# A decoder block with routed experts on one core: the last five token steps in an order of their own, zero rows written from earlier counts, and five products that nobody reads

## The chip, the core and the metric

The kernel runs on one core of a Trainium2 chip. A core has TensorE (PE, matrix products), VectorE (DVE), ScalarE (ACT), GpSimd (POOL) and SyncE (SP, here only a queue that issues transfers). Each engine takes its instructions strictly in the order of its own program, and engines wait for one another at semaphores. The metric is the device time of one execution in microseconds.

## The reference

4096 tokens of 256 numbers pass through three parts, each with a layer norm ahead and a residual behind:

```python
x = x + _L0_attn_ref(_layernorm(x), ...)    # retention, 4 heads, sequences of 64, gate mish(x @ wg)
x = x + _L0_xattn_ref(_layernorm(x), ctx, ctx, ...)   # per token: softmax over 16 x 16 head pairs
x = x + _L0_ffn_ref(_layernorm(x), ...)     # 16 experts, top 4, plus a shared feed-forward

top_w, top_i = jax.lax.top_k(softmax(x @ w_gate.T), 4)
routed = sum over the 4 chosen e of top_w * ((silu(x @ wg[e]) * (x @ wu[e])) @ wd[e])
shared = silu(x @ sg) * (x @ su) @ sd
```

All of it is float32.

## The kernel before, in words

**Token part.** The tokens are 32 tiles of 128. One step of the program works on five tiles at once, each in another stage: `T[0]` the newest (first norm, its product with the retention weights), `T[1]` retention, `T[2]` residual 1 and queries, `T[3]` the cross attention, `T[4]` router, shared feed-forward and the scatter. Tile t is in stage s in step t + s, so there are 36 steps, of which the last four have fewer and fewer tiles. The order of work in a step is written out by hand for each engine in its function `step`, and `steps` runs it: some steps peeled, the middle ones in a loop. A call such as `at(T[3], values, 0)` is skipped where the stage has no tile.

Cross attention is the costly stage. For each quarter q of the heads VectorE makes products (`q_prod`, tile `prod`) and sums them (`q_sum`); `soft_max` and `soft_sub` (tile `score_sub`) prepare the exponential, `soft_exp` on ScalarE makes `prob`; GpSimd multiplies `prob` with the values (`values`, tile `av`), and VectorE sums that (`a_sum`, tile `attn`), divides (`a_norm`) and, after TensorE's `cross_out`, adds residual 2. Then come the norm's steps on ScalarE, its bias on GpSimd (`ln_shift`, tile `ln_bias`), `ln3_out` on ScalarE (tile `row`), `logits` on TensorE, `route_exp`, the choice of four experts on VectorE, and `ranks` on TensorE, which counts how many rows each expert has had so far. `rows_pick` and `rows_out` give the four row numbers `row_u` of each token, and `scatter` writes the tile's rows to four places of `expert_rows` in HBM, on GpSimd's queue. `shared_in` (weights `w_sg`, `w_su`), `shared_silu`, `shared_mul` (tile `sh_a`), `shared_out` and `residual3` (tile `x3`) are the shared feed-forward, which SyncE stores with `store_x3`.

**Zero rows.** In `expert_rows` each expert has a region, filled from its start. The last tile of 128 rows of an expert is only partly filled, and the rest must be zero rows with a harmless token number. So once the counts of tile 30 are known, `tails` (VectorE) casts them to `tail_i`, and 2 x 128 zero rows (tile `padding`) are written for each expert behind its count, 8 on SyncE's queue (`fill_tails`), 8 on ScalarE's (`tails`). GpSimd scatters tile 31 only once they have landed (`fill_out`), since that scatter may write over them.

**Between the parts.** VectorE turns the last counts into a table of 144 tiles of rows: which expert, which row to start at (lines 1326 to 1354; TensorE helps with one product, line 997, `past_it`). `tab_out` says that it is ready. GpSimd then adds the pad token's zeros four times, one after the other (line 540, `pad_token`), to start four semaphores.

**Expert part.** For each of the 144 tiles: SyncE loads the rows (`load_rows`), TensorE turns them (line 1009), multiplies up (1019), turns (1027), multiplies down (1034); ScalarE and VectorE work between, and GpSimd adds the result to the output rows (line 531, an accumulating indirect transfer). Eight results can wait for GpSimd. An add waits for all adds of the expert before, and the first four wait for one another.

In the program's listing below, `T[0]` to `T[4]` are the tiles of a step. In the rows of the trace buffer numbers are left out, so tile `x` stands for `x1`, `x2` and `x3`, and `row` for `row3`.

## Time and profile before

| | |
|---|---|
| median of 3 runs | 1160.25 us (1159.81 to 1160.55) |
| profiled execution, its own time | 1158.26 us |
| its span | 1156.5 us |
| TensorE busy | 1023.3 us, 88% |
| GpSimd busy | 808.5 us, 70% |
| VectorE busy | 798.5 us, 69% |
| ScalarE busy | 749.1 us, 65% |

The span is what the profiler saw from the first to the last instruction; 1.8 us of the execution's own time lie around it. Times in rows are microseconds from the start of the span. Token steps fill the span to about 772 us, the expert part begins at 783. The page's slices show the place of the change: in slices of 28.9 us TensorE is at 9 tenths up to the 24th, then at 6, 5 and 3, then at 8 and 9 to the end. "Idle" of an engine is followed by the instruction that ended it; "issue" is time for which the profile shows no cause. A line number can be that of a helper.

### The profile page before, as it was taken

Reading aid. Unit: us, or ns where it says so; the run is one execution under the profiler, and the core shown is the slowest. Engines: PE = TensorE matmul, PEld = TensorE weight load, DVE = VectorE, ACT = ScalarE, POOL = GpSimd, SP = SyncE. Lnnn points to the kernel's source line nnn. Section 1 sums busy time; section 2 is a strip of 40 time slices with the busy share of each in tenths; the row PEclk is TensorE's granted clock in tenths of the full one; section 3 lists DMA queues with packets and bytes.
Section 4 is the critical chain, followed back from the end, with each engine's and each line's share of the span. In section 5 each row is a group of like instructions: output and inputs, shape, how many; then the busy total and the mean of one; then the engine's idle time right before and its main releaser. Section 6 shows DMA issues by size and latency. Waiting matters only on the chain. (4 is left out here: it accounts for less than half of the span.)

```text
span 1156.5 us, 26297 instructions
## 1 busy us (share of the span) xinstructions
PE 1023.3 (88%) x5474; PEld 762.3 (66%) x5474; DVE 798.5 (69%) x1924; ACT 749.1 (65%) x2546; POOL 808.5 (70%) x672
## 2 busy tenths in 40 slices
PE   4879999999999999999999996538999999999996
PEld 3646666666666666666666664426777777777775
DVE  4489989989989989989989988622333333333332
ACT  3578888888888788788788786223444444444443
POOL 1178788788788788788788787723676656656665
PEclk9799999999999999999999998668999999999998
DMA  6111211211211221111121121354676667667675
GB/s 214 39 34 58 84 49 56 79 53 56 72 59 56 66 65 56 63 68 56 60 71 56 57 86 43 102 144 88 107 119 113 113 104 114 111 104 115 104 114 74
DMA packets 83209, 94.97 MB, mean 82 GB/s; under 512 B 13043, under 2 KB 74451, under 8 KB 83158
## 3 DMA queue, kind: packets, MB, share of 16 engines
q0 software_dynamic: 27456, 37.31, 18.8%
q1 hardware_dynamic: 53094, 53.45, 15.9%
q10 hardware_dynamic: 2608, 3.55, 1.2%
q8 instruction: 30, 0.49, 0.2%
q14 instruction: 21, 0.17, 0.1%
HBM read 45.94 MB, written 48.32 MB: 82 GB/s over the span
## 5 line engine op out<-in xcount | busy, mean ns | idle before, releaser
L467 POOL TENSOR_TENSOR av<-prob,kv 128x1024 f32<-128x1024 f32 x128 | 362.4, 2854 | 0.5 <-ACT prob L698 0.4
L492 POOL DMA_INDIRECT expert_rows<-row,row_u x128 | 128.7, 1006 | 110.1 <-DVE row_u L1268 86.3
L1019 PE MATMUL bank<-w_gu,prod 128*128 x576 | 197.2, 465 | 1.3 <-ACT prod L764 1.1
L1365 DVE COPY av<-bank 88x256 f32<-88x256 f32 x144 | 60.6, 421 | 157.9 <-PE bank L1027 157.3
L1170 DVE TENSOR_REDUCE attn<-av 128x64 f32<-128x1024 f32 x128 | 155.4, 1214 | 12.3 <-POOL av L467 9.1
L531 POOL DMA_INDIRECT out_x<-av,token x72 | 111.1, 1543 | 70.4 <-DVE weight L1375 23.0
L1136 DVE TENSOR_TENSOR prod<-bank,kv 128x1024 f32<-128x1024 f32 x128 | 150.1, 1215 | 4.4 <-ACT kv L558 4.3
L1142 DVE TENSOR_REDUCE bank<-prod 128x64 f32<-128x1024 f32 x128 | 153.2, 1219 | 0.0
L1034 PE MATMUL bank<-w_d,av 88*128 x576 | 148.1, 379 | 0.0
L1019 PEld LDWEIGHTS bank<-w_gu,prod 128*128 128x128 f32 x576 | 110.1, 192 | 41.3 <-issue 3.5
L769 ACT ACTIVATE prod<-bank 128x176 f32<-128x176 f32 x144 | 45.7, 317 | 102.5 <-PE bank L1019 101.8
L1034 PEld LDWEIGHTS bank<-w_d,av 88*128 88x128 f32 x576 | 97.9, 190 | 7.9
L531 POOL DMA_INDIRECT out_x<-att_t,token x36 | 55.5, 1543 | 38.9 <-issue 13.8
L531 POOL DMA_INDIRECT out_x<-ret_terms,token x36 | 55.5, 1543 | 27.8 <-ACT av L776 6.9
L1009 PEld LDWEIGHTS bank<-ident,prod 128*128 128x128 f32 x288 | 41.0, 143 | 45.9 <-issue 30.9
L1374 DVE CAST token<-prod 128x1 uint32<-128x1 f32 x144 | 22.2, 154 | 70.1 <-issue 50.8
L776 ACT ACTIVATE av<-bank,weight 128x256 f32<-128x256 f32 x72 | 34.1, 473 | 52.2 <-PE bank L1034 51.5
L647 ACT ACTIVATE gvar_log<-gvar,small 128x4 f32<-128x4 f32 x32 | 9.5, 298 | 89.5 <-DVE gvar L1217 89.5
L846 PE MATMUL bank<-xT,w_qk 128*128 128x128 f32 x512 | 66.1, 283 | 0.0
L846 PEld LDWEIGHTS bank<-xT,w_qk 128*128 128x128 f32 x512 | 60.5, 194 | 3.5
L1009 PE MATMUL bank<-ident,prod 128*128 128x128 f32 x288 | 55.8, 276 | 7.4 <-DMA prod<-expert_rows 7.4
L764 ACT ACTIVATE prod<-bank 128x256 f32<-128x256 f32 x144 | 55.2, 383 | 9.5 <-PE bank L1009 9.2
(175 smaller groups left out, 2405.4 us busy)
## 6 DMA issues: line engine op xcount, KB each, us to landing
prod<-expert_rows SPq DMA_DIRECT2D x144, 136.5 KB
w_gu<-in_w_gu SPq DMA_DIRECT2D x16, 352.0 KB
xin<-in_x SPq DMA_DIRECT2D x32, 128.0 KB, 3.0
ctx_t<-in_ctx_t SPq DMA_DIRECT2D x32, 128.0 KB
xres<-in_x SPq DMA_DIRECT2D x32, 128.0 KB
out_x<-x SPq DMA_DIRECT2D x32, 128.0 KB
w_d<-in_w_d SPq DMA_DIRECT2D x16, 176.0 KB
expert_rows<-padding SPq DMA_DIRECT2D x8, 273.0 KB, 3.0
```

The source lines that it names most:

```text
L467: nc.gpsimd.tensor_tensor(o, pr.unsqueeze(2).to_broadcast([P, QH, XD, XH]), vv.unsqueeze(1).to_broadcast([P, QH, XD, XH]), ALU.mult).then_ ...
L492: pl.indirect_dma_start(rows_dram, bass.IndirectOffsetOnAxis(ap=row_u[T.p][:, k:k + 1], axis=0), row3[T.p][:, :], None).then_inc(scat_done ...
L531: pl.indirect_dma_start(out, bass.IndirectOffsetOnAxis(ap=token[b][:, :], axis=0), ye[b], None, compute_op=ALU.add).then_inc(add_done[k], 16)
L764: nc.scalar.activation(xeT[p].rearrange("p a b -> p (a b)"), bank[p][:, 0:D], ACT.Copy).then_inc(S["eT_sb"], 1)
L846: last = mm(bank[1][:, f * P:(f + 1) * P], w_qk[:, k, f, :], xT1[:, k, :], start=(k == 0), stop=(k == KC - 1))
L1009: last = nc.tensor.transpose(bank[p][:, k * P:(k + 1) * P], xe[b][:, k * P:(k + 1) * P], ident[:, :])
L1019: last = mm(bank[2 + p][:, 0:2 * INNER], xeT[p][:, k, :], w_gu[:, bass.ds(e, 1), k, :].rearrange("p e n -> p (e n)"), start=(k == 0), stop ...
L1034: last = mm(bank[6 + p][:, 0:D], aeT[p][:, k, :], w_d[:, bass.ds(e, 1), k, :].rearrange("p e n -> p (e n)"), start=(k == 0), stop=(k == 1))
L1136: v.tensor_tensor(prod[:, q % 2, :].rearrange("p (h g d) -> p h g d", h=QH, g=XH), qq.unsqueeze(2).to_broadcast([P, QH, XH, XD]), kk.unsqu ...
L1142: v.tensor_reduce(scores[:, q * QH * XH:(q + 1) * QH * XH], prod[:, q % 2, :].rearrange("p (a d) -> p a d", d=XD), AX_X, ALU.add).then_inc ...
L1170: v.tensor_reduce(attn[:, q * QH * XD:(q + 1) * QH * XD], av[:, q % 2, :].rearrange("p (a g) -> p a g", g=XH), AX_X, ALU.add).then_inc(S[" ...
L1365: v.tensor_copy(aeT[p].rearrange("p a b -> p (a b)"), bank[4 + p][0:HI, 0:D]).then_inc(S["eaT_sb"], 1)
```

## The change

In the rows below, as the program lists them, a name ends in its buffer number: `x30` is buffer 0 of `x3`, so a tile with an even number; `x31` is buffer 1, a tile with an odd one; likewise `row30` and `row31`.

1. `steps` takes a function `drain` for each of GpSimd, ScalarE, TensorE and VectorE. It stands for the last five steps, 31 to 35. Its calls are the same as those of the five steps (without the skipped ones), in a new order, freely mixed over the tiles; `Z[1]` is tile 31, `Z[5]` tile 27. SyncE keeps its steps.
2. The counts for the zero rows are taken after tile 29 instead of tile 30, so three tiles of zero rows (`TAIL = 3`) are written for each expert instead of two. All 16 writes are on SyncE's queue, in step 33 instead of 34; ScalarE's eight are gone. GpSimd waits for them ahead of the scatter of tile 30 instead of tile 31.
3. Two waits are added: `route_exp` on `row_out` of the tile before, `a_sum` of quarter 0 on `attnn_out` of the tile before.
4. Five products of `ident` and `w_xkv` into `bank6` stand behind the table's product; nothing reads them.

```diff
-TAILS = 8
+TAIL = 3
...
-        def steps(eng, body):
+        def steps(eng, body, fill=None, drain=None):
...
-            for c in range(LOOP0 + 2 * LOOPS, NT + STAGES - 1):
+            for c in range(LOOP0 + 2 * LOOPS, NT - 1 if drain else NT + STAGES - 1):
                 body(0, c)
+            if drain:
+                drain()
...
-                for e in range(TAILS):
-                    r = sp.value_load(tail_i[0:1, e:e + 1], min_val=0, max_val=ROWS - 2 * P)
+                for e in range(E):
+                    r = sp.value_load(tail_i[0:1, e:e + 1], min_val=0, max_val=ROWS - TAIL * P)
...
-                if peeled and c == NT + STAGES - 3:
+                if peeled and c == NT + STAGES - 1 - TAIL:
                     fill_tails()
...
             def route_exp(T):
+                past(act, S["row_out"], T.t)
...
-            def tails():
-
-                act.wait_ge(S["tail_out"], 1)
-                for e in range(TAILS, E):
...
+            for w in range(5):
+                mm(bank[6][:, :], ident[:, :], w_xkv[:, w % KC, :], start=True, stop=True)
...
             def a_sum(T, q):
+                past(dve, S["attnn_out"], T.t if q == 0 else 0)
...
             def tails():
 
-                dve.wait_ge(S["base_out"], NT - 1)
+                dve.wait_ge(S["base_out"], NT + 1 - TAIL)
...
+            def drain():
+                Z = [None] + [tile_at(0, NT - t) for t in range(1, 6)]
...
+                rows_pick(Z[3])
+                tails()
...
+                soft_sub(Z[1])
+                a_sum(Z[2], 2)
+                a_sum(Z[2], 3)
+                a_norm(Z[2])
...
+                rows_out(Z[1])
+                shared_mul(Z[1])
```

SyncE's queue, steps 32 and 33. Before, from the store of tile 28 (`x30`) to the first zero-row write, in step 34:

```order
L385 DMA out_x<-x30 128x256 [waits xall_out]
L370 DMA w_gu<-in_w_gu 128x704
L372 DMA w_d<-in_w_d 88x512
L385 DMA out_x<-x31 128x256 [waits xall_out]
L370 DMA w_gu<-in_w_gu 128x704
L372 DMA w_d<-in_w_d 88x512
L379 TENSOR_LOAD tail_i [waits tail_out]
L379 ISA x2
L380 ISA
L380 DMA expert_rows<-padding 128x2x273
```

Now, from the same store:

```order
L390 DMA out_x<-x30 128x256 [waits xall_out]
L375 DMA w_gu<-in_w_gu 128x704
L377 DMA w_d<-in_w_d 88x512
L384 TENSOR_LOAD tail_i [waits tail_out]
L384 ISA x2
L385 ISA
L385 DMA expert_rows<-padding 128x3x273
```

The zero-row writes now stand ahead of the store of tile 29 (`x31`) and of the last weights, and still behind the store of tile 28.

ScalarE's order around the result of tile 28, which that store waits for (`prob1` is tile 31's exponential, `x30<-bank7` tile 28's result). Now:

```order
L620 ACTIVATE exp_l,sum_l<-bank3,neg_max 128x16 [waits lmax_out,row_out]
L748 ACTIVATE prob0<-score_sub 128x256 [waits av_out,sub_out]
L675 ACT_TABLE_LOAD [waits sha_out]
L675 ACTIVATE sh_s<-bank1 128x384 [waits sg_ps]
L678 ACT_TABLE_LOAD
L748 ACTIVATE prob1<-score_sub 128x256 [waits av_out,sub_out]
L743 ACTIVATE x30<-bank7 128x256 [waits x3_done0,shd_ps]
```

Tile 28's result is copied behind tile 31's exponential; before it was copied in step 32, two steps ahead of it.

GpSimd, from the value products of tile 31 (`prob1`) to the first pad add. Before:

```order
L467 TENSOR_TENSOR av<-prob1,kv1 128x1024 [waits attn_out,prob_out] x4
L492 DMA expert_rows<-row30,row_u0 69632x273 [waits row_out,rows_out]
L492 DMA expert_rows<-row30,row_u0 69632x273 x2
L450 TENSOR_SCALAR ln_bias2<-neg_mean2,rstd2 128x1 [waits ln3_out,ln3_rstd]
L492 DMA expert_rows<-row30,row_u0 69632x273
L492 DMA expert_rows<-row31,row_u1 69632x273 [waits fill_out,row_out,rows_out]
L492 DMA expert_rows<-row31,row_u1 69632x273 x3
L537 CAST pad_token<-padding 128x1 [waits dump_in,tab_out]
```

Now, from the last of them:

```order
L472 TENSOR_TENSOR av<-prob1,kv1 128x1024 [waits attn_out,prob_out]
L497 DMA expert_rows<-row31,row_u1 69632x273 [waits row_out,rows_out]
L497 DMA expert_rows<-row31,row_u1 69632x273 x3
L455 TENSOR_SCALAR ln_bias2<-neg_mean2,rstd2 128x1 [waits ln3_out,ln3_rstd]
L497 DMA expert_rows<-row30,row_u0 69632x273 [waits fill_out,row_out,rows_out]
L497 DMA expert_rows<-row30,row_u0 69632x273 x3
L497 DMA expert_rows<-row31,row_u1 69632x273 [waits row_out,rows_out]
L497 DMA expert_rows<-row31,row_u1 69632x273 x3
L594 CAST pad_token<-padding 128x1 [waits dump_in,tab_out]
```

The scatter of tile 29 (the first `row31`) now follows the value products of tile 31, and the wait for the zero rows stands ahead of eight scatters instead of four.

TensorE, from the router's product of the last tile to the table's product. Before:

```order
L838 MATMUL bank3<-w_route,xT3 128x16
L895 MATMUL bank1<-xT3,w_sg 128x128 [waits xT3_sb,shs_out,rot_parts]
L895 MATMUL bank1<-xT3,w_sg 128x128 x5
L895 MATMUL bank2<-xT3,w_su 128x128 [waits sha_out,xT3_sb,pass_out,v_out]
L895 MATMUL bank2<-xT3,w_su 128x128 x5
L880 MATMUL bank3<-chosen,before 128x16 [waits base_out,chosen_out,gvar_out,expl_out,att_out]
L881 MATMUL bank3<-row_base,ident 128x16
L882 MATMUL bank3<-chosen,ones 128x16
L914 MATMUL bank7<-w_sd,sh_a 128x256 [waits xall_out,sha_out,x2_out,x1_out]
L914 MATMUL bank7<-w_sd,sh_a 128x256 x2
L821 MATMUL bank7<-x21,ident 128x256
L997 MATMUL bank0<-past_it,small 1x288 [waits past_out]
```

Now, from the ranks of the last tile:

```order
L1032 MATMUL bank3<-chosen,ones 128x16
L1045 MATMUL bank1<-xT3,w_sg 128x128 [waits xT3_sb,shs_out]
L1045 MATMUL bank1<-xT3,w_sg 128x128 x5
L1064 MATMUL bank7<-w_sd,sh_a 128x256 [waits sha_out,x2_out]
L1064 MATMUL bank7<-w_sd,sh_a 128x256 x2
L971 MATMUL bank7<-x20,ident 128x256
L1064 MATMUL bank7<-w_sd,sh_a 128x256 [waits sha_out,xall_out]
L1064 MATMUL bank7<-w_sd,sh_a 128x256 x2
L971 MATMUL bank7<-x21,ident 128x256
L1265 MATMUL bank0<-past_it,small 1x288 [waits past_out]
L1268 MATMUL bank6<-w_xkv,ident 128x512 x5
```

The shared products with `w_sg` and the shared outputs of tiles 30 and 31 now stand between the ranks and the table's product, and the five products behind it. On VectorE `shared_mul` of tile 31, which stood ahead of `rows_pick`, now stands behind `rows_out` and ahead of the count chain.

## Rows read from the trace of the kernel before

**Rows 1.** Windows: stretch, length, busy us (records) by engine, PE clock, DMA share, GB/s.
```profile
400.00:500.00 100.00, 91.55 (x535) 67.45 (x536) 92.14 (x192) 85.58 (x306) 83.20 (x77) 1.00 0.22 70
...
665.10:734.20 69.10, 51.38 (x270) 36.10 (x269) 60.62 (x118) 45.94 (x154) 54.05 (x45) 0.90 0.22 69
...
900.00:1000.00 100.00, 100.00 (x483) 76.61 (x482) 38.29 (x162) 43.43 (x121) 61.20 (x41) 1.00 0.67 110
```

**Rows 2.** Chain that ended last, 660 to 836: start, us, what.
```profile
778.78 3.81 DMA out_x<-padding,pad_token
...
797.41 3.80 DMA out_x<-av,token
...
833.92 0.91 PE bank L1034 x4
```

**Rows 3.** Timeline of VectorE: start, us, engine, line, operation [idle before, who ended it].
```profile
665.11 2.35 DVE L1142 TENSOR_REDUCE bank<-prod 128x64 f32<-128x1024 f32 x2
...
734.16 0.42 DVE L1155 TENSOR_TENSOR score_sub<-bank,score_max 128x256 f32<-128x256 f32 x1
...
742.68 0.87 DVE L1261 CAST tail_i<-row_base 1x16 int32<-1x16 f32 x1
...
771.49 0.56 DVE L1274 TENSOR_TENSOR sh_a<-bank,sh_s 128x384 f32<-128x384 f32 x1 [3.51 <-PE bank L895]
...
772.65 0.17 DVE L1326 TENSOR_TENSOR cnt<-row_base,small 128x16 f32<-128x16 f32 x1
...
777.78 0.47 DVE L1354 TENSOR_SCALAR table<-first_row 1x144 int32<-1x144 f32 x1
```

**Rows 4.** Timeline of GpSimd: last value products, last bias, last scatter.
```profile
735.13 11.15 POOL L467 TENSOR_TENSOR av<-prob,kv 128x1024 f32<-128x1024 f32 x4 [0.44 <-ACT prob L698]
...
753.83 0.27 POOL L450 TENSOR_SCALAR ln_bias<-neg_mean,rstd 128x1 f32<-128x1 f32 x1 [1.80 <-issue]
...
777.26 0.96 POOL L492 DMA_INDIRECT expert_rows<-row,row_u  x1 [0.30 <-issue]
```

**Rows 5.** Timeline of ScalarE, the last tile.
```profile
754.52 8.48 ACTq L692 DMA_DIRECT2D expert_rows<-padding  x8
763.11 0.60 ACT L656 ACTIVATE row<-x,ln_bias,rstd 128x256 f32<-128x256 f32 x1 [9.47 <-issue]
...
768.87 0.49 ACT L617 ACTIVATE sh_s<-bank 128x384 f32<-128x384 f32 x1 [0.87 <-PE bank L895]
769.38 1.28 ACT L620 ACT_TABLE_LOAD   x1
```

**Rows 6.** Timeline of TensorE, the last tile.
```profile
765.93 2.91 PE L895 MATMUL bank<-xT,w_sg 128*128 128x128 f32 x12
...
772.20 1.54 PE L914 MATMUL bank<-w_sd,sh_a 128*128 128x256 f32 x6 [0.39 <-DVE sh_a L1274]
773.57 0.60 PE L821 MATMUL bank<-x,ident 128*128 128x256 f32 x2
775.03 0.64 PE L997 MATMUL bank<-past_it,small 16*1 16x288 f32 x2 [0.86 <-DVE past_it L1338]
```

**Rows 7.** Windows while SyncE's zero rows (750) and ScalarE's (756) were written.
```profile
750.00:752.00 2.00, 1.74 (x5) 0.70 (x3) 0.23 (x1) 0.00 (x0) 1.70 (x2) 0.50 0.96 337
...
756.00:758.00 2.00, 0.00 (x0) 0.00 (x0) 0.00 (x0) 0.00 (x0) 0.00 (x0) 0.50 1.08 230
```

**Rows 8.** SyncE: its zero-row writes in the timeline, their landing, its longest wait.
```profile
744.54 8.77 SPq L380 DMA_DIRECT2D expert_rows<-padding  x8
...
DMA to landing us min/median/max: 2.5/3.0/4.8
...
SPq L385 <- ACT x L685: 97.7, 5, 20.8
```

**Rows 9.** Groups of instructions, 661 to 773: busy us, mean ns, idle before.
```profile
L1170 DVE TENSOR_REDUCE attn<-av 128x64 f32<-128x1024 f32 x16 | 19.4, 1214 | 3.3 <-POOL av L467 3.2
...
L832 PE MATMUL bank<-w_xkv,ctx_t 128*128 128x512 f32 x12 | 6.4, 655 | 0.0
```

More of the change, by code:

```diff
@@ L47 @@
 LOOP0 = 6
+FILL = 4
 LOOPS = (NT - 1 - LOOP0) // 2
@@ L274, in build @@
         x3_done = [sem(f"x3_done{p}") for p in range(2)]
-        def steps(eng, body):
-            for c in range(LOOP0):
+        def steps(eng, body, fill=None, drain=None):
+            if fill:
+                fill()
+            for c in range(FILL if fill else 0, LOOP0):
                 body(0, c)
@@ L505, in step @@
                 at(T[3], values, 3)
-                if type(n) is int and c == NT + STAGES - 2:
-                    pl.wait_ge(S["fill_out"], 16 * (E + 2 * SPARE))
                 at(T[4], scatter, 0)
@@ L514, in step @@
                 at(T[4], scatter, 3)
-            steps(pl, step)
+            def drain():
+                Z = [None] + [tile_at(0, NT - t) for t in range(1, 6)]
+                ln_shift(Z[1], 0)
+                rot_sum(Z[2])
+                ln_shift(Z[3], 1)
+                values(Z[4], 0)
+                values(Z[4], 1)
+                values(Z[4], 2)
+                values(Z[4], 3)
+                group_affine(Z[2])
+                scatter(Z[5], 0)
+                scatter(Z[5], 1)
+                scatter(Z[5], 2)
+                rot_sum(Z[1])
+                gate(Z[2])
+                ln_shift(Z[4], 2)
+                values(Z[3], 0)
+                ln_shift(Z[2], 1)
+                values(Z[3], 1)
+                values(Z[3], 2)
+                values(Z[3], 3)
+                scatter(Z[5], 3)
+                group_affine(Z[1])
+                gate(Z[1])
+                ln_shift(Z[3], 2)
+                scatter(Z[4], 0)
+                ln_shift(Z[1], 1)
+                scatter(Z[4], 1)
+                scatter(Z[4], 2)
+                values(Z[2], 0)
+                values(Z[2], 1)
+                scatter(Z[4], 3)
+                values(Z[2], 2)
+                values(Z[2], 3)
+                values(Z[1], 0)
+                values(Z[1], 1)
+                values(Z[1], 2)
+                ln_shift(Z[2], 2)
+                values(Z[1], 3)
+                scatter(Z[3], 0)
+                scatter(Z[3], 1)
+                scatter(Z[3], 2)
+                scatter(Z[3], 3)
+                ln_shift(Z[1], 2)
+                pl.wait_ge(S["fill_out"], 16 * (E + 2 * SPARE))
+                scatter(Z[2], 0)
+                scatter(Z[2], 1)
+                scatter(Z[2], 2)
+                scatter(Z[2], 3)
+                scatter(Z[1], 0)
+                scatter(Z[1], 1)
+                scatter(Z[1], 2)
+                scatter(Z[1], 3)
+            steps(pl, step, None, drain)
             def add_rows(j, turn, b):
@@ L761, in xT_out @@
+            steps(act, step, None, drain)
             def xT_out(j, p):
@@ L996, in _ @@
+            steps(pe, step, None, drain)
             pe.wait_ge(S["past_out"], 1)
@@ L1300, in step @@
                 at(T[4], shared_mul)
-                if type(n) is int and c == NT + STAGES - 2:
-                    dve.wait_ge(S["tail_out"], 1)
                 at(T[4], rows_pick)
-                if type(n) is int and c == NT + STAGES - 3:
-                    tails()
                 at(T[1], gate_mish)
@@ L1325, in _ @@
+            steps(dve, step, None, drain)
             dve.wait_ge(S["rows_out"], NT)
```

354 lines of the change are left out of this document (344 added, 10 removed).

## The prediction

> **What bounds the kernel now.** I read the busy time by stretch first. In the token part VectorE is busy 92% of a steady stretch; in the last steps, 665.1 to 734.2, it has 60.6 us of work in 69.1 us, and no other engine has as much; from 900 to 1000 TensorE is busy all the time [rows 1]. Then the chain that ended last. It leaves the token part through the table of expert tiles, runs over the four adds of the pad token on POOL's queue (first at 778.78), the first add of a real tile at 797.41, and only at 833.9 comes to TensorE's products, which it does not leave again until the last adds [rows 2]. So TensorE sets the pace of the last 320 us, but what sets its start is when POOL begins with the pad adds: POOL is behind until 833.9. Whatever moves the first pad add moves the end by as much.
>
> POOL's first pad add waits for two things that came together in the run before: the table was written at 777.78 + 0.47 = 778.25 [rows 3], and POOL's own scatters of the last tile ended at 777.26 + 0.96 = 778.2 [rows 4]. The new time is therefore the later of two chains, and I work out both. I count both from one instruction, the subtraction in the softmax of tile 31 on VectorE, at 734.16 before [rows 3]; call its new time S.
>
> **When S comes.** The new order of VectorE starts from the same place, the two score sums of tile 28 at 665.11 [rows 3]. Of the 60.6 us of work that stood ahead of S, the last two sums of attention of tile 30, its division, its second residual, and the reciprocal, the shared product and the row numbers of tile 29 now stand behind it: two sums at 1.2 us [rows 9] and some 1.3 us of small ones, 3.7 us. The cast of the counts, 0.87 us [rows 3], now stands ahead. That is 57.8 us of work, and S is at 722.9 if VectorE never waits. It waited 69.1 - 60.6 = 8.5 us before. If it waits as long, S is at 731.4. Following the new order by these durations, I find that POOL cannot start the products of tiles 29 and 30 much before their exponentials on ScalarE, as before, and VectorE then waits for the first sums of tile 29. Most of the wait stays, so I take S = 731, with 722.9 and 737 as ends. The late end is for this: SyncE loads context and residual of tile 31 behind its store of tile 27, and that store waits for ScalarE's copy, which the new order puts far back, after the second group statistics; SyncE's stores are already what its queue waits for most [rows 8].
>
> **Chain one, the table.** POOL's last product of tile 31 ended at 735.13 + 11.15 = 746.3 [rows 4], 12.1 after S. Now POOL still has a product and a half of tile 30 to finish at S, so 12.9. From 746.3 to the table, 778.25, were 32.0 us. Of them:
> - 9.0 go away. The bias of the last normalisation was ready at 753.83 + 0.27 = 754.1 [rows 4], but ScalarE did its eight zero-row writes first (8.48 us from 754.52) and normalised at 763.11, with 9.47 idle before it [rows 5]. Those writes are no longer ScalarE's. Next late is the bias itself, at the same place, so the gain is whole.
> - 1.9 come in. Before, both shared products (twelve records 2.91 us [rows 6], at a granted clock of 0.50 just before [rows 7]) stood ahead of the ranks, and the count chain on VectorE began at 772.65. Now only one stands ahead of the ranks, which saves about 2.7, but VectorE multiplies the shared part of tile 31 ahead of the count chain, and that needs the other twelve products, its silu (0.49 [rows 5]) and the product (0.56 [rows 3]): the chain then starts at about 773.1 on the old clock. TensorE's product for the table (775.03 before [rows 6]) now stands behind both shared outputs, of tile 30 and of tile 31, at 2.1 us each (from 772.20 to 774.2 [rows 6]), and the second waits for ScalarE's copy of the first, which stands behind silu and the table load, 1.28 [rows 5]. I get 774.2 for the copy of tile 30, 777.0 for the product instead of 775.03: 1.9 later.
> - 0.8 come in from tile 30's silu and row weights, which now stand in the gaps of tile 31's normalisation.
>
> Chain one: S + 12.9 + 32.0 - 9.0 + 1.9 + 0.8 = S + 38.6 = 769.6.
>
> **Chain two, the zero rows.** All 16 writes are now SyncE's, each of three tiles of rows instead of two, 128 x 3 x 273 x 4 bytes = 419 KB, 6.71 MB in all instead of 4.48. The counts for them are ready some 8 us ahead of S (before, 742.68, [rows 3]). But SyncE cannot use that: its queue holds the store of tile 28 ahead of them, and ScalarE makes tile 28's result only behind the exponential of tile 31, about S + 0.9. Then store, two weight loads, and the first zero-row write goes out near S + 3. Eight of them took 8.77 us, 1.2 each [rows 8], so sixteen are issued by S + 22. Whether the data keep up is the open cost, since 419 KB in 1.2 us would be 345 GB/s. The rows give both sides: 337 GB/s at 0.96 of the DMA engines while SyncE's writes ran, 230 at 1.08 while ScalarE's ran [rows 7]. With 0.66 MB of store and weights ahead (2 us) and 3 us to landing [rows 8], the last lands at S + 2 + 2 + 19.9 + 3 = S + 27 at the fast end, S + 2 + 2 + 29.2 + 3 = S + 36 at the slow one. I take S + 30: half the bytes at the fast rate, half at about 245.
>
> The rows don't say why the second eight went slower: another queue, or the regions of experts 8 to 15. The Trainium skill, DMA: Bandwidth & Descriptors (Issuing engines are not separate DMA queues), says that transfers of all issuers run on the same 16 DMA engines, and that a second issuer saves only issuing time. By that rule the queue is not the cause and the second half stays slow, which is my S + 30; were it the queue, it would be S + 27.
>
> POOL waits for all of them ahead of tile 30's scatters (before: ahead of tile 31's alone), so eight scatters are queued behind the wait instead of four, and the pad adds behind those. A scatter of the last tile took 0.96 with 0.30 idle ahead of it [rows 4]: 10.1 for eight. Chain two: S + 30 + 10.1 = 771.1, and the first pad add 0.6 later, as before: 771.7.
>
> **The rest.** The five products without a reader stand between the table's product and the wait for the first expert tile. Twelve such records took 6.4 us [rows 9]; ten are 5.3 at this clock and up to 10 at the slow one, in a pause of 7.5 us or more. They may delay or speed TensorE's first tile by 2 us; the cover is POOL, which starts adding at 797.41 only after its pads. If that cover were gone they would cost those 2 us. The two new waits (the exponential of the router on the row weights of the tile before, the first attention sum on the division of the tile before) are on work of the same engine many instructions back: nothing, at most 0.03 us a step, 1 us. The last weight load lands behind the zero rows, near S + 34, before TensorE asks for it. GpSimd's wait for the scatters and the stores of the results are done by then.
>
> **The sum.** The first pad add at 771.7 instead of 778.78: -7.1. Chain two decides by some 2 us. The profiled execution took 1158.26 with a span of 1156.5; it would take 1151.2. The median of the runs shown is 1160.25, 2.0 more, so I say 1153.2.
>
> **Rivals.**
> - *The zero rows come too late, and the kernel is slower.* Place: POOL's wait ahead of tile 30's scatters. At 230 GB/s throughout, the first pad add is at S + 36 + 10.1 + 0.6 = S + 46.7, which is later than before from S = 732 on. For it: the slow rate was seen for 8 us on end, half again as many bytes, SyncE stuck ahead of them. Against: 337 was seen too. With S = 736 it gives +4, 1164.3. Chance 0.12.
> - *VectorE's waits go and the writes run fast.* S = 724: chain one 762.6, chain two S + 27 + 10.1 = 761.1, pad add at 763.1, -15.7, 1144.6. For it: four engines have slack in 712 to 734. Against: the chain ScalarE, POOL, VectorE of a tile is as long as before. Chance 0.16.
> - *Nothing to be seen.* Both ends are a little late (S + 47 by 732), or TensorE's first tiles take POOL's place as the late ones by as much as is gained. 1160. Chance 0.10.
> - *The change does not do what it says*: the zero rows "from the third last tile's counts" start at the store's release, not at the counts, some 11 us after them. That is inside my forecast; were the store out of the way, chain two would end near 761 and chain one would decide, 2 us better.
>
> **How the numbers follow.** My forecast, -2.3 to -12, has 0.62. A measurement of this kernel tells 0.2%, 2.3 us, from no change. Faster: 0.62 + 0.16 = 0.78; same 0.10; slower 0.12. The range reaches from just short of the fast rival, 1145, to a little over no change, 1161; beyond each end I leave about 0.1.
>
> **What would show it.** Right: the subtraction of tile 31 within 728 to 735; the last normalisation on ScalarE directly behind its bias; SyncE's first zero-row write about 3 us behind the subtraction and the sixteenth some 19 later; POOL idle for "zero rows landed" ahead of eight scatters in a row; the first pad add within 767 to 777, and from there to the end the same 377.7 us as before. Wrong: the pad adds start when the table is written and not behind the scatters (chain two was overrated); the zero rows issued before the subtraction; TensorE not continuous from 55 us after the first pad add; or steady steps that are longer than before, from the two new waits.

## The result, and the profile after

The changed kernel takes 1163.7 us (median of 9 runs, 1160.72 to 1165.27) where the kernel before took 1159.82 beside it (1157.07 to 1161.64): ratio 1.0028, interval 1.0019 to 1.0037. On two later occasions, each with 12 runs, the same kernel stood at 1.0015 [1.0004, 1.0027] and 1.0008 [0.9996, 1.0021]. It is slower by 0.1 to 0.3% (the third interval includes no change), and not faster by 0.6% as forecast. The forecast's first rival is what happened. The profiled execution took 1162.6 us with a span of 1160.4, against 1158.26 and 1156.5.

From the first pad add to the end nothing changed: 1156.5 - 778.78 = 377.7 before [rows 2], 1160.4 - 782.88 = 377.5 now. So the whole loss stands ahead of that add, and the two chains of the prediction can be read one by one. "S" is again the start of VectorE's softmax subtraction for tile 31.

VectorE of the changed kernel (start, us, engine, line, operation, in brackets the idle time before it and who ended it):

```profile
712.87 0.42 DVE L1376 SCALAR_TENSOR_TENSOR x<-bank,xres 128x256 f32<-128x256 f32 x1 [1.54 <-DMA xres<-in_x]
727.77 2.88 DVE L1532 CAST tail_i<-row_base 1x16 int32<-1x16 f32 x1
737.03 0.37 DVE L1425 TENSOR_TENSOR score_sub<-bank,score_max 128x256 f32<-128x256 f32 x1
739.69 2.06 DVE L1449 TENSOR_TENSOR attn_n<-attn,prob_rec 128x256 f32<-128x256 f32 x1
774.43 0.56 DVE L1545 TENSOR_TENSOR sh_a<-bank,sh_s 128x384 f32<-128x384 f32 x1 [3.94 <-PE bank L971]
780.13 0.28 DVE L1754 TENSOR_SCALAR table<-first_row 1x144 int32<-1x144 f32 x1
```

S is 737.03 (734.16 in [rows 3]), and the table is written at 780.41, which is S + 43.4. The cast of 16 numbers took 2.88 us.

SyncE's queue, the same kernel:

```profile
738.15 0.34 SPq L390 DMA_DIRECT2D out_x<-x  x1
740.49 20.14 SPq L385 DMA_DIRECT2D expert_rows<-padding  x16
784.99 4.81 SPq L429 DMA_DIRECT2D prod<-expert_rows  x5
```

and in the chain of waits the last of the 16 writes, with what hangs on it (start, us, what):

```profile
760.26 11.27 DMA expert_rows<-padding
771.69 0.77 issue
772.45 1.01 POOL expert_rows L497
...
781.43 2.60 DMA expert_rows<-row,row_u
784.10 0.45 SPq L428
784.99 2.53 DMA prod<-expert_rows
787.66 0.68 PE bank L1279 x2
```

The counts were ready at 730.65, but the first write left SyncE at 740.49, behind the store of tile 28. The last was issued at 760.26 and needed 11.27 us to land: the DMA engines were behind the queue. GpSimd:

```profile
760.25 0.27 POOL L455 TENSOR_SCALAR ln_bias<-neg_mean,rstd 128x1 f32<-128x1 f32 x1 [4.36 <-issue]
772.45 1.01 POOL L497 DMA_INDIRECT expert_rows<-row,row_u  x1 [11.94 <-DMA expert_rows<-padding]
781.43 0.97 POOL L497 DMA_INDIRECT expert_rows<-row,row_u  x1 [0.30 <-issue]
782.88 1.62 POOL L597 DMA_INDIRECT out_x<-padding,pad_token  x1 [0.28 <-POOL pad_token L594]
801.59 1.54 POOL L588 DMA_INDIRECT out_x<-av,token  x1 [4.13 <-issue]
```

It idles 11.94 us for the zero rows, then issues eight scatters in a row, and the pad adds start at 782.88, 4.1 later than in [rows 2]. The chain now runs from the last scatter over the load of the first rows straight to TensorE, at 787.66, and no longer over the pad adds. ScalarE:

```profile
737.43 0.42 ACT L748 ACTIVATE prob<-score_sub 128x256 f32<-128x256 f32 x1 [9.21 <-DVE score_sub L1425]
737.75 0.37 ACT L743 ACTIVATE x<-bank 128x256 f32<-128x256 f32 x1
763.60 0.60 ACT L714 ACTIVATE row<-x,ln_bias,rstd 128x256 f32<-128x256 f32 x1 [3.55 <-DMA expert_rows<-row,row_u]
```

The first two rows are the exponential of tile 31 and, behind it, the result of tile 28 that SyncE's store waited for. The third is the last normalisation; it did not start with its bias (760.52) but when tile 29's scatters, out of the same row buffer, had landed.

### The profile page after: what moved, and what is told of

Read it like the earlier page. It is cut to its first block and busy times, and to the rows that moved or that the text cites. A ratio compares the mean times of both kernels' runs of the same rounds, so it can differ in the third digit from the quotient of the medians.

```text
span 1160.4 us, 26312 instructions
## 1 busy us (share of the span) xinstructions
PE 1031.5 (89%) x5484; PEld 765.6 (66%) x5484; DVE 801.9 (69%) x1924; ACT 748.9 (65%) x2546; POOL 809.8 (70%) x672
## 5 line engine op out<-in xcount | busy, mean ns | idle before, releaser
L982 PE MATMUL bank<-w_xkv,ctx_t 128*128 128x512 f32 x128 | 60.3, 594 | 1.2 <-DMA ctx_t<-in_ctx_t 1.2
```

Source lines behind the costliest of these rows:

```text
L982: mm(bank[6][:, :], ctx_t[T.p][:, k, :], w_xkv[:, k, :], start=(k == 0), stop=False)
```

## The experiments

All ratios are to the kernel before, on the same chip in turn, 11 or 12 runs each (9 for after's first row, 5 or 6 for e8, e12 and e16), with a 95% interval. "After" is the changed kernel. Four sets were run: e1 to e4, e5 to e8, e9 to e12 and e13 to e16. Only the second and the last hold a run of after, so elsewhere a difference to after is read across sets, whose ratios for after itself differ by 0.2%.

| | ratio | S | table written | first pad add | span |
|---|---|---|---|---|---|
| before | 1 | 734.16 | 778.25 | 778.78 | 1156.5 |
| after, first time | 1.0028 | 737.03 | 780.41 | 782.88 | 1160.4 |
| after, second (e5) | 1.0015 | 737.34 | 779.41 | 781.69 | 1161.1 |
| after, third (e13) | 1.0008 | 736.40 | 779.76 | 781.49 | 1159.5 |
| e1 two waits only | 0.9999 | 735.71 | 779.63 | 780.16 | 1157.9 |
| e2 zero rows only | 0.9981 | 739.20 | 778.79 | 779.31 | 1155.6 |
| e11 order only | 1.0033 | 733.20 | 770.86 | 781.49 | 1159.6 |
| e6 two tiles of zeros | 0.9973 | 736.98 | 775.99 | 776.53 | 1153.4 |
| e10 store not held up | 0.9984 | 736.41 | 777.05 | 777.58 | 1156.0 |
| e3 writes ahead of store | 0.9976 | 736.46 | 777.99 | 778.52 | 1155.5 |
| e9 cast on ScalarE | 0.9982 | 732.58 | 774.32 | 776.59 | 1154.5 |
| e7 e3 + row buffer | 0.9976 | 736.89 | 776.61 | 777.14 | 1155.6 |
| e8 e7 + table first | 0.9932 | 736.46 | 771.77 | 772.76 | 1149.8 |
| e12 e8 + e9 | 0.9916 | 735.52 | 771.92 | 772.45 | 1152.5 |
| e4 no five products | 0.9995 | 732.17 | 775.33 | 776.33 | 1154.2 |
| e14 the same again | 1.0001 | 738.79 | 780.11 | 784.27 | 1162.3 |
| e15 ten products | 1.0011 | 735.06 | 776.82 | 779.82 | 1158.0 |
| e16 e12, no five | 0.9908 | 735.02 | 771.95 | 772.48 | 1150.7 |

Positions are in us and come from one profile each, the ratio from all runs. A profile can lie 3 to 5 us from the median of its kernel: e4's is of 1156.04 (median 1159.86), e14's of 1164.22 (1161.04), e12's of 1154.67 (1150.04), e11's of 1161.44 (1164.01). Span minus first pad add is between 376.3 and 379.4 in all but e12's profile, where it is 380.1.

**Theory and rivals.** Theory A: the zero rows, late behind a store and slow on the DMA engines, hold eight scatters. Theory B: 6.7 MB of zero rows is too much wherever it stands. Theory C: the new order is itself the slow part. Then the two small parts: the waits, and the five products.

**e1, the two waits alone.**

```
+                past(act, S["row_out"], T.t)
+                past(dve, S["attnn_out"], T.t if q == 0 else 0)
```

> The kernel before with the two new waits alone (the router's exponential on the row weights of the tile before, the first attention sum on the division of the tile before). The kernel after was 1.2 to 1.4 us behind before already when the last steps began, and gained that in one early step between 60 and 83 us. If the waits are the cause: one early step 1.2 us longer here as well, steady steps 21.7 us, time +1 us (ratio 1.001). If the cause lies elsewhere (the longer program or its place in memory): no early shift, ratio 1.000.

0.9999 [0.9986, 1.0012]. No cost shows, within 1.4 us. The shift of an early step is not in this profile (83.04 - 61.41 = 21.6 between two first norms, where after had 82.70 - 59.61 = 23.1), and it is in that of e2, which lacks these waits (23.2). It differs from one execution to the next: three profiles of the same kernel after reach the division of tile 28 at 685.30, 686.69 and 683.84. So positions below are read against S, and differences of a microsecond between profiles say nothing.

**e2, the zero rows alone,** in the old order.

```
-                if peeled and c == NT + STAGES - 3:
+                if peeled and c == NT + STAGES - 4:
                     fill_tails()
...
-                if type(n) is int and c == NT + STAGES - 2:
+                if type(n) is int and c == NT + STAGES - 3:
                     pl.wait_ge(S["fill_out"], 16 * (E + 2 * SPARE))
```

> Before's order of the last steps with the new zero rows alone: counts after tile 29, three tiles of rows for each of 16 experts, all on SyncE's queue in step 33, GpSimd's wait ahead of tile 30's scatters. Theory A (what made the kernel after slow is that the writes start late, behind a store held up by ScalarE's new order, and that eight scatters hang on their landing): here the counts come about 21 us ahead of S and the store of tile 28 isn't late, so the writes run at about S - 20 to S + 8, tile 30's scatters don't wait, ScalarE's last normalisation gains 9 us, and the first pad add comes 5 to 9 us earlier than 778.8: 1151 to 1155, ratio 0.993 to 0.996. Theory B (6.7 MB of zero rows is itself too much for the DMA engines, wherever it stands): scatters, context loads and stores beside the writes are late, S moves, no gain or a loss: ratio 0.999 to 1.004.

0.9981 [0.9970, 0.9991]. Faster, so theory B falls as the cause of a loss, but far less than the 9 us of ScalarE's writes promised, and short of the 0.993 to 0.996 that was expected. Two things stand against it in the rows. The cast stands ahead of S here too and took 2.29 us, and S is 5 later than in the profile of before. And GpSimd's old order has the last bias behind the wait, as its rows show:

```profile
759.81 1.01 POOL L492 DMA_INDIRECT expert_rows<-row,row_u  x1 [8.51 <-DMA expert_rows<-padding]
761.13 0.97 POOL L492 DMA_INDIRECT expert_rows<-row,row_u  x1 [0.30 <-issue]
762.40 0.97 POOL L492 DMA_INDIRECT expert_rows<-row,row_u  x1 [0.30 <-issue]
763.41 0.27 POOL L450 TENSOR_SCALAR ln_bias<-neg_mean,rstd 128x1 f32<-128x1 f32 x1
```

ScalarE had the inverse deviation ready at 757.97 and waited 5.80 us for this bias.

**e11, the order alone:** counts after tile 30 and two tiles of zero rows, as before, all 16 writes on SyncE.

```
-TAIL = 3
+TAIL = 2
...
-                pl.wait_ge(S["fill_out"], 16 * (E + 2 * SPARE))
                 scatter(Z[2], 0)
...
                 scatter(Z[2], 3)
+                pl.wait_ge(S["fill_out"], 16 * (E + 2 * SPARE))
                 scatter(Z[1], 0)
...
                 rows_pick(Z[3])
-                tails()
...
                 rows_pick(Z[2])
+                tails()
                 rows_out(Z[2])
```

> The new order of the four engines with zero rows by the old rule: counts after tile 30, two tiles of rows for each expert, wait ahead of tile 31's scatters; all 16 writes on SyncE's queue. In the new order the counts of tile 30 come only at S + 22. Theory A (with this order the zero rows decide whatever their bytes, unless earlier counts are taken): written from 760 to 778, landed near 781, four scatters 5.1, pad add near 786.5, later than after's 782: ratio 1.004 to 1.006. Theory C (the order itself is the slow part and the new zero rows cost nothing more): as after, 1.001 to 1.003.

1.0033 [1.0017, 1.0048]. VectorE of this kernel:

```profile
733.20 0.38 DVE L1425 TENSOR_TENSOR score_sub<-bank,score_max 128x256 f32<-128x256 f32 x1
753.26 0.16 DVE L1532 CAST tail_i<-row_base 1x16 int32<-1x16 f32 x1
770.65 0.21 DVE L1754 TENSOR_SCALAR table<-first_row 1x144 int32<-1x144 f32 x1
```

and GpSimd:

```profile
776.23 0.97 POOL L497 DMA_INDIRECT expert_rows<-row,row_u  x1 [16.06 <-DMA expert_rows<-padding]
781.49 1.62 POOL L597 DMA_INDIRECT out_x<-padding,pad_token  x1 [0.28 <-POOL pad_token L594]
```

This is the clearest run. The order brings the table forward as it should: it is written at 770.86, S + 37.7, while it took S + 44.1 before. But nothing comes of it, since the zero rows land at 775.3 and the last scatters and the pad adds stand behind them. So theory C falls as the account of the late table. But the order is not free: its counts of tile 30 are cast at S + 20.2 (753.42), where before had them at S + 9.4 (743.55, [rows 3]), and with the old rule it loses 0.3%. In this order the zero rows decide, under the old rule and the new one. The ratio lies between the two forecasts, and the first pad add came 5 us earlier than the 786.5 of theory A, since the last write landed 2.73 us after its issue.

**e6, fewer bytes:** two tiles instead of three, still from tile 29's counts. That is enough for these inputs, not for all.

> The kernel after with two tiles of zero rows for each expert instead of three, still from tile 29's counts (enough for the rows of these inputs, not for every input): 4.5 MB instead of 6.7, all else as it was. Theory A (the writes start late and run at 230 to 260 GB/s, and eight scatters wait for their landing): sixteen writes take 18 to 20 us instead of 27 to 28, landed near S + 27, first pad add 4 to 6 us earlier, then the table (S + 43) decides: 1158 to 1160, ratio 0.999 to 1.001. Rival (issuing, not bytes, sets the pace): still 1.2 us a write and no less, landed near S + 32, at most 2 us gained.

0.9973 [0.9959, 0.9986], 4.5 us better than after in the same set (median 1157.09 against 1161.62). GpSimd:

```profile
764.32 1.01 POOL L497 DMA_INDIRECT expert_rows<-row,row_u  x1 [5.78 <-DMA expert_rows<-padding]
776.53 1.62 POOL L597 DMA_INDIRECT out_x<-padding,pad_token  x1 [0.28 <-POOL pad_token L594]
```

and SyncE:

```profile
740.45 18.45 SPq L385 DMA_DIRECT2D expert_rows<-padding  x16
```

GpSimd's scatter starts at S + 27.3 and not at S + 35.4. The rival was half right: the 16 issues take 18.45 us against 20.14, 1.15 us each, so issuing sets most of the pace of two-tile writes. Of the 8 us that three tiles add, 1.7 are issuing, and the rest is the backlog behind the last issue. The table now decides (775.99), and it came at S + 39.0 and not at the S + 43 of the expectation.

**e10 and e3, the stuck queue,** from two sides. e10 changes ScalarE's order only, e3 SyncE's only:

```
-                soft_exp(Z[1])
                 residual3(Z[4])
+                soft_exp(Z[1])
```

```
-                if peeled and c == NT + STAGES - 1 - TAIL:
+                if peeled and c == NT + STAGES - 2 - TAIL:
                     fill_tails()
```

> The kernel after with the shared result of tile 28 copied by ScalarE ahead of the exponential of tile 31 instead of behind it; SyncE's program is untouched. Theory A (what held the zero rows back was only this store ahead of them in SyncE's queue): the first write goes out about 1 to 3 us behind the counts, near 732 and not at 740.5, as with SyncE's own order changed; last zero rows landed near 762, pad add near 778 behind the table, ratio 0.997 to 0.999. Rival (the copy isn't ready there and ScalarE waits, or something else holds SyncE): writes later than 736, no gain on after.

> The kernel after with one edit: SyncE issues the zero rows ahead of the store of tile 28, so that they start at the counts (730.7 in after) and not at 740.5. Theory A (the stuck queue): the last zero rows land by 763 to 765 instead of 771.7, eight scatters end by about 775, and the table (780.4 in after, with 3.5 us of ScalarE's wait for a scatter in it) decides: first pad add at 777 to 780 instead of 782.9, 1158 to 1161. Theory C (the order itself is the slow part, its table comes at S + 43): first pad add not earlier than 780.4, at most 2.5 us gained on after, still not faster than before.

0.9984 [0.9969, 0.9999] and 0.9976 [0.9963, 0.9990]: both faster than before, e10 only just clear of no change. SyncE of e10:

```profile
728.26 0.34 SPq L390 DMA_DIRECT2D out_x<-x  x1
731.02 19.91 SPq L385 DMA_DIRECT2D expert_rows<-padding  x16
```

and its GpSimd:

```profile
759.76 1.01 POOL L497 DMA_INDIRECT expert_rows<-row,row_u  x1 [1.77 <-DMA expert_rows<-padding]
777.58 1.62 POOL L597 DMA_INDIRECT out_x<-padding,pad_token  x1 [0.28 <-POOL pad_token L594]
```

One call moved by one place on ScalarE, and the writes start at 731.02 instead of 740.49; GpSimd waits 1.77 us for them instead of 11.94. In both kernels the table decides (777.05 and 777.99), as theory A had it, and in both it is still near S + 41.

**e9, the cast.** It is taken from VectorE and given to ScalarE.

```
-                v.tensor_copy(tail_i[0:1, :], row_base[0:1, :]).then_inc(S["tail_out"], 1)
+                nc.scalar.activation(tail_i[0:1, :], row_base[0:1, :], ACT.Copy).then_inc(S["tail_out"], 1)
```

> The kernel after with the cast of the counts moved from VectorE to ScalarE, which is idle there. Theory A (the cast is held for 2.9 us only because it runs beside a GpSimd product on VectorE, and delays S by that): S 2.5 to 2.9 us earlier, and all behind it as much, since the stuck store also follows S: 2 to 3 us faster than after in the same set, ratio to before 0.999 to 1.001. Rival (VectorE would have waited for the same GpSimd product anyway): S where it was, no gain.

0.9982 [0.9971, 0.9993]. S is 732.58 (4.5 earlier than after, of which 2.9 are the cast and 1.5 stood ahead of it already), ScalarE's cast took 0.21 us. Here too the eight scatters end behind the table (776.11 against 774.32), so the scatters, and not the table, still decide. Why the cast was long can be read in after, on GpSimd:

```profile
726.78 1.01 POOL L497 DMA_INDIRECT expert_rows<-row,row_u  x1 [0.17 <-issue]
727.82 2.79 POOL L472 TENSOR_TENSOR av<-prob,kv 128x1024 f32<-128x1024 f32 x1
735.30 2.81 POOL L472 TENSOR_TENSOR av<-prob,kv 128x1024 f32<-128x1024 f32 x1 [4.69 <-DVE attn L1441]
```

The value product ends at 730.61, the cast at 730.65. In all 13 profiles in which this cast overlaps a product, before's among them, it ends 0.02 to 0.06 us behind the product, whatever its own length (0.85 to 2.91). Where no product ran, the same cast took 0.16 (e4, e11). The division of tile 30 meets the next product: it took 2.06 us where others took 0.42, and ends at 741.75, 0.24 behind the first of three products from 738.67 (8.53 us in all, so 741.51).

The Trainium skill, SBUF — State Buffer (SBUF: two separate sides), has a rule for this: VectorE and GpSimd share one pair of ports as an exclusive lock, which a VectorE instruction in a two-port mode needs, or one with two inputs in SBUF while GpSimd's reads SBUF; the later one waits for the whole instruction of the other. The division, with two inputs in SBUF, agrees. The cast has one input, and no trace shows in which mode it ran; its length agrees with a wait for the whole product, but by its record it starts 0.05 us ahead of the product in after, so the order of the two is not clear from the rows.

**e7, e8, e12: what follows if all of it is mended.** e7 is e3 with a third buffer for rows and row numbers of tile 31. e8 also puts TensorE's product for the table ahead of the last shared output, and VectorE's shared product behind the count chain:

```
                 rows_out(Z[1])
-                shared_mul(Z[1])
...
             v.tensor_scalar(past_it[:, 1, :], ...).then_inc(S["past_out"], 1)
+            shared_mul(tile_at(0, NT - 1))
```

e12 is e8 with e9's cast.

> The kernel with early writes (zero rows issued ahead of the store of tile 28) and a third buffer for the rows and row numbers of tile 31, so that its last normalisation does not wait for tile 29's scatters to land. With early writes alone that wait was 4.29 us on ScalarE, and the table at 778.0 decided, while the scatters were over at 774.4. Theory A: the normalisation starts directly behind its bias, the table comes 3.7 us earlier, at S + 37.8, scatters end no later than it: first pad add about 3.5 us earlier, ratio 0.995 to 0.996 against before. Rival (the scatters of tile 30, still amid the zero rows, are next in line by as much): gain under 1 us.

> As the one with a third row buffer, and TensorE's product for the table moved ahead of the shared output of tile 31, VectorE's shared product of tile 31 behind the count chain. Theory A: the count chain on VectorE starts behind the row numbers (768.8 with early writes alone) and not behind the shared product (772.6), so the table comes 3 us earlier again, about S + 35; POOL then begins its pads when the eight scatters are through, near S + 35.5; the result of tile 31 is stored 1 us later, in cover. Ratio 0.992 to 0.994. Rival (TensorE's first tile needs the result of tile 31 and is late by what the table gains, or the scatters decide): no gain on the one before.

> The version with early writes, a third row buffer and the table's product first (0.993 against before, S at 736.5, first pad add at S + 36.3), and the cast of the counts on ScalarE. If S comes 2.5 to 2.9 us earlier, all behind it should too, except the landing of the zero rows, which hangs on the counts and not on S: pad add near 771 instead of 772.8, 1149.5 to 1151, ratio 0.991 to 0.992. If the landing (762.4, eight scatters to 772.3) is what decides, it stays at 0.993.

0.9976 [0.9960, 0.9991], 0.9932 [0.9912, 0.9952], 0.9916 [0.9898, 0.9933]. e7 gave nothing to be measured over e3, against the 0.995 to 0.996 expected. Its normalisation does start 0.50 behind its bias, but in that profile the bias came at 760.10 and not at 757.76, since TensorE was at a granted clock of 0.50 until past 752 (in e3 it was 0.89 in 748 to 752 and 1.00 in 752 to 756) and the residual of tile 31 waited 3.03 us for it instead of 1.10. e8 brought 5 us where 3 were expected; whether the buffer is part of that was not tried apart. e12 has the lowest ratio of the versions that keep every product: 1150.04 us median against 1161.01. But its interval overlaps that of e8, and its first pad add is only 0.3 earlier, so a gain of the cast on top of e8 is not shown. Its GpSimd:

```profile
759.95 1.01 POOL L502 DMA_INDIRECT expert_rows<-row,row_u  x1 [1.10 <-DMA expert_rows<-padding]
766.37 0.97 POOL L502 DMA_INDIRECT expert_rows<-row_last,row_u_last  x1 [1.58 <-DVE row_u_last L1544]
772.45 1.62 POOL L602 DMA_INDIRECT out_x<-padding,pad_token  x1 [0.28 <-POOL pad_token L599]
```

The zero rows cost a wait of 1.10 us, the last scatters wait for their row numbers, and the pad adds start behind the table.

**The five products.** After without them, twice, and with ten; and e12 without them (e16).

```
-            for w in range(5):
-                mm(bank[6][:, :], ident[:, :], w_xkv[:, w % KC, :], start=True, stop=True)
```

> The kernel after without the five products that nobody reads. Theory A: they stand in TensorE's pause (4.6 us of it, 377 to 382, that is 777.95 to 782.5, while the first rows land at 787.7) and cost nothing; without them TensorE's first tile may run at a lower granted clock: same time within 1 us. Rival: they were part of the loss, 1 us or more faster without them.

> After without the five products, again. It was 0.9995 of before where after was 1.0028 and 1.0015 on other occasions. In its one profile the cast of the counts took 0.16 us and not 2.9, and S came 4.9 us earlier, all of it ahead of the products. Theory A (chance of one profile and one set; the products cost nothing): within 0.1% of after here. Rival (the products, or the shorter program, change how the last steps fall): 0.2% or more faster than after again, with the short cast in the profile again.

> After with ten products without a reader instead of five. Theory A: ten take 7 to 9 us, from 778 to 786, still ahead of the first rows (787.7, 786.5): at most 1 us slower, ratio to before 1.001 to 1.004. Rival (each product costs in proportion, 3 to 4 us for five): 1.005 or more.

> The version with early writes, third row buffer, table's product first and the cast on ScalarE (0.9916), without the five products. There the first rows land 2 to 3 us behind the table, 4.6 us of products may stand in TensorE's way by 2 us, but GpSimd is behind until about 830 in any case. Theory A: the same within 1 us, 0.990 to 0.993. Rival (they are paid for): 0.988 to 0.989.

Without: 0.9995 [0.9983, 1.0007] and 1.0001 [0.9989, 1.0012]; after beside the second, 1.0008 [0.9996, 1.0021]. Ten: 1.0011 [0.9997, 1.0025]. e16: 0.9908 [0.9894, 0.9922]. Within the last set the intervals overlap (0, 5 and 10 products: 1.0001, 1.0008, 1.0011), and so do those of e12 and e16. Across sets they do not all: e4's lies below that of after's first occasion. The traces say where that difference stands. TensorE of after:

```profile
777.95 4.56 PE L1268 MATMUL bank<-w_xkv,ident 128*128 128x512 f32 x10
787.66 0.66 PE L1279 MATMUL bank<-ident,prod 128*128 128x128 f32 x2 [5.15 <-DMA prod<-expert_rows]
```

The products end 5 us before the first rows land. From the first pad add to the end are 377.5, 379.4 and 378.0 us with five, 377.9 and 378.0 without, 378.2 with ten. In the first profile without them the cast ran free and S was early. VectorE of e4:

```profile
725.62 0.16 DVE L1530 CAST tail_i<-row_base 1x16 int32<-1x16 f32 x1
732.17 0.37 DVE L1423 TENSOR_TENSOR score_sub<-bank,score_max 128x256 f32<-128x256 f32 x1
```

In the second it did not. VectorE of e14:

```profile
729.66 2.75 DVE L1530 CAST tail_i<-row_base 1x16 int32<-1x16 f32 x1
738.79 0.37 DVE L1423 TENSOR_TENSOR score_sub<-bank,score_max 128x256 f32<-128x256 f32 x1
```

So the products cost nothing that shows; a cost of a microsecond or two is within the intervals. The collision of the cast depends on how an execution falls. It may be one reason why after stood at 1.0028 once and at 1.0008 another time, but that is not shown: all three profiles of after have the long cast (2.88, 2.87, 2.75 us). e5 and e13 are after in those two later sets; e13 came out below the 1.0015 to 1.003 expected:

> The kernel after, unchanged, as the yardstick of this set. The kernel without the five products was level with before (ratio 0.9995) where after had been at 1.0028, and its trace put all of the difference ahead of those products (first pad add at 776.3 against 782.9, the same 377.5 to 377.9 us from there to the end). Theory A (the products cost nothing; an execution's state in the last steps varies, a cast of 0.16 or of 2.9 us among it): this runs nearer to before than 1.0028, 1.000 to 1.003. Rival (the products are the difference): 1.003 again.

> The kernel after once more, as the yardstick beside the next two: 1.0015 to 1.003 against before.

## Why the prediction was wrong, step by step

The first pad add was forecast at 771.7 and came at 782.88, 11.2 late: 6.0 by S, 4.5 by the landing of the zero rows (S + 34.5 for S + 30), 0.7 by what stands between landing and pad add. With only one of the two large misses chain two would still have ended a little ahead of 778.78 (776.9 with S at 731, 777.7 with the landing at S + 30). But chain one failed as well: its table, written at 780.41, allows a pad add at 780.9 and no earlier.

1. **From the first pad add to the end the same 377.7 us: right in number** (377.5). The path was another: the chain that ended last in after leaves the last scatter for the load of the first rows and TensorE, which it reaches at 787.66, and no longer runs over the pad adds. **The two waits and the five products at nothing: no cost shows** (e1; e4, e14, e15).
2. **S = 731: missed by 6, at its late end of 737.** VectorE reached its last steps 1.4 late (666.55 for 665.11). From there it worked 59.3 us, for 57.8 in the prediction, and waited 11.2, for 8.5. The prediction took 731 for its own 731.4; that makes 6.0. Of the work, 2.0 more are the cast and the rest is 0.5 less. The prediction priced the cast at 0.87 from [rows 3] and did not ask why 16 numbers take 0.87 there: that one too ended with a GpSimd product, and only its last part had been seen. It took 2.88 where it now stands. With the cast away S was 732.6 (e9), and 733.2 in e11. Among the waits is the residual's transfer, 1.54 at 712.87, behind the store of tile 27, which the prediction had as its late end (0.46 in e5); what made the waits longer as a whole is open.
3. **Chain one, S + 38.6: the order's own part right, one wait missed.** e11 has S + 37.7. In after it is S + 43.4, since the ScalarE gain of 9 us was called whole, "next late is the bias itself, at the same place". Next late were tile 29's scatters: the new order put them behind the value products of tile 31, they were issued at 750.9 to 755.9 into the zero rows, and the normalisation of tile 31 writes the buffer that they read. ScalarE waited 3.55 us for them. The bias itself was 23.5 behind S, where the prediction's numbers put it at 20.7 (19.9 in [rows 4], and 0.8 for the product and a half). So the normalisation starts 2.8 + 3.1 late, and the chain behind it is 1.0 shorter than worked out.
4. **Chain two, S + 30 for the landing: this failed, and this chain decided.** The start was right (predicted S + 3, came at S + 3.5). The data rate was not. The prediction took 337 GB/s at 0.96 of the engines as what the DMA engines can do and halved the bytes between it and 245 (which by its own sum is S + 30.7). That row of [rows 7] is the best two microseconds of a burst. The windows of after (stretch, length, busy us of TensorE, its weight loads, VectorE, ScalarE and GpSimd, granted clock, DMA share, GB/s) show what follows such a start:

```profile
742.00:744.00 2.00, 1.44 (x4) 0.97 (x5) 1.85 (x4) 0.38 (x1) 2.00 (x1) 0.50 1.00 337
744.00:746.00 2.00, 1.49 (x4) 0.46 (x3) 0.47 (x3) 0.00 (x1) 2.00 (x2) 0.50 1.09 285
758.00:760.00 2.00, 0.64 (x8) 0.53 (x6) 1.00 (x4) 1.92 (x8) 0.00 (x0) 1.00 1.15 255
765.00:770.00 5.00, 4.43 (x22) 4.40 (x22) 1.29 (x9) 2.43 (x6) 0.00 (x0) 0.50 1.16 226
```

   The writes begin at 740.5, and from 744 on the rate is down, in the first experts' regions and on SyncE's queue alone. So the slow rate needs neither ScalarE's queue nor the regions of experts 8 to 15, and the slow row was the one to take for all 6.71 MB. Nor are those regions slow by themselves: in e11, with two-tile writes, the last ones ran at a DMA share of 0.67, and the last landed 2.73 us after its issue:

```profile
772.00:774.00 2.00, 1.04 (x3) 0.19 (x1) 0.00 (x0) 0.00 (x0) 0.00 (x0) 1.00 0.67 237
```

   At the slow end the prediction's own working gives S + 36; it came at S + 34.5 (S + 33.0 in e5). The whole burst of before would have said the same: 4.48 MB from 744.5 to about 765.5, so an estimate of 31.5 us for 6.71 MB, landed at S + 34.5. The Trainium skill, DMA: Bandwidth & Descriptors (Issuing engines are not separate DMA queues), which the prediction cited against the queue as cause, agrees with the rows: the rate fell on one queue. The prediction drew too little from it: it kept the fast rate for the first half.
5. **Eight scatters 10.1 us: right** (772.45 to 782.40, 9.95). Pad add: S + 34.5, 0.9 until the first scatter, 9.95, 0.5 = S + 45.9, against S + 40.7 predicted and S + 44.6 before. Of the 4.1 us lost, 2.9 are S and 1.2 this sum.
6. **"Were the store out of the way ... 2 us better", and chain one would decide: the mechanism right, the size too small** (e10, e3). Against the two later profiles of after, the first pad add came 4 us earlier in e10, since the landing had been later than thought.
7. **The rival that happened had chance 0.12.** It named the place, POOL's wait ahead of tile 30's scatters, and its price, S + 46.7 (measured S + 45.9). That its 1164.3 lies so near the measured 1163.7 is in part luck: it knew neither of the cast nor of the late table, and later medians of after were 1161.62 and 1162.05. What spoke for it (the slow rate for 8 us on end, half again the bytes, SyncE stuck) was true in each point; "337 was seen too" was the only thing against.

## What to carry to other kernels

A rate for a long burst is bytes over the time from first issue to last landing of the longest burst that the trace has, never its best window. Where a transfer moves onto a queue whose instructions wait, look for the call that feeds the waiting instruction ahead of it: moving that one call by one place brought the transfers 9.5 us forward here, at no cost that shows (e10). Once a chain is shortened, look for the next instruction that reuses a buffer of a transfer still under way.

## What the runs showed of the hardware that was not expected

- A VectorE cast of 16 numbers took up to 2.91 us beside a GpSimd product, ending 0.02 to 0.06 us behind it in 13 profiles, and 0.16 without; on ScalarE 0.21. A division of 128 x 256 took 2.06 instead of 0.42 in the same company.
- Back-to-back zero-row writes start at 337 GB/s at a DMA share of 1.00 and are at 285 at 1.09 two microseconds later, 255 and 226 at 1.15 and 1.16 further on. More engine time for fewer bytes; why is open, since no run took the HBM side apart. The last write landed 11.27 us after its issue.
- TensorE's granted clock in the last steps differed between profiles: in after it was 0.50 from 740 to 754, in e9 0.90 already in 744 to 748. The residual of tile 31 waited 3.02 us for TensorE in after and 1.10 in e3.
- Of the products that nobody reads, five ended 5 us before the first rows of after, and TensorE's first four products of the expert part took 2.71 us at a granted clock of 0.50 (788 to 796). Ten ended 1.2 us before them in e15, and the same four took 1.45 us at 1.00. It gained nothing: from the first pad add to the end were 378.2 us.
